# Attention weights split once and kept in DRAM, weight units with three row buffers and ScalarE's DMA queue

## The edit

- The split QKV weights of turns 0 to 3 are stored in DRAM (`w_dram`, 1.5 MB each). For turns 4 to 7, which need the same weights, the tile `w` is loaded from there ("wl") and the "w" pieces are left out.
- The "w" pieces that are left lie at slots 11, 13, 15 and 17 and no longer at 15 to 18.
- The weight units have three row buffers instead of two, with loads at other slots. The rounded unit has its own SBUF tile.
- The loads of down rows, the stores of turned gate/up units and the loads for `feed` are issued by ScalarE and no longer by SyncE. Turned down units are written straight to their place in SBUF; their way through DRAM (`wdT_dram`) is gone.
- The normalised attention output is written over `out_copy` and stored from there; the tile `attnT` is gone, and `copy_out` waits for the store before it.
- Embedding: six buffers for the hidden rows instead of three, and small tiles elsewhere.

```diff
     h_dram = nc.dram_tensor("h_scratch", (NT, P, D), F32, kind="Internal").ap()
     attnT_dram = nc.dram_tensor("attnT_scratch", (G, P, B * S), F32, kind="Internal").ap()
+    w_dram = nc.dram_tensor("w_scratch", (G, P, 3 * 2 * KC * P), F32, kind="Internal").ap()
     wguT_dram = nc.dram_tensor("wguT_scratch", (P, KC, 2 * I_FF), BF16, kind="Internal").ap()
-    wdT_dram = nc.dram_tensor("wdT_scratch", (I_FF, D), BF16, kind="Internal").ap()
...
-        wdT, srow, attn_in = parts(xT[:, :, :, :].rearrange("p a k n -> p (a k n)").bitcast(F32),
-                               NI * D // 2, NF * P, LOADS * KC * P)
-        wguT, woT = parts(late, KC * I_FF, KC * D)
+        wguT, attn_in = parts(xT[:, :, :, :].rearrange("p a k n -> p (a k n)").bitcast(F32),
+                              KC * I_FF, LOADS * KC * P)
+        wdT, woT, srow = parts(late, NI * D // 2, KC * D, NF * P)
...
-    unit_rounded = late[:, 3 * WIDE:4 * WIDE].bitcast(BF16).rearrange("p (u n) -> p u n", n=WIDE)
+    ROWS = 3
+    unit_rows = late[:, 0:ROWS * WIDE].rearrange("p (u n) -> p u n", n=WIDE)
+    unit_grid = late[:, ROWS * WIDE:(ROWS + 1) * WIDE]
...
-    W_SLOT = 15
+    W_SLOTS = [11, 13, 15, 17]
     FIRST_SCORES = 19
...
-    UNIT_AT = {"g": [{"load": -14, "max": 3, "bar": 8, "round": 11, "turn": 20},
-                     {"load": 4, "max": 9, "bar": 13, "round": 17, "turn": 28},
-                     {"load": 13, "max": 18, "bar": 20, "round": 50, "turn": 58}],
-               "d": [{"load": -14, "max": 3, "bar": 9, "round": 12, "turn": 20},
-                     {"load": 4, "max": 8, "bar": 14, "round": 17, "turn": 28},
-                     {"load": 13, "max": 18, "bar": 20, "round": 50, "turn": 58}]}
+    UNIT_AT = {"g": [{"load": -20, "max": 3, "bar": 8, "round": 11, "turn": 20},
+                     {"load": -16, "max": 5, "bar": 13, "round": 16, "turn": 28},
+                     {"load": 5, "max": 15, "bar": 20, "round": 50, "turn": 57}],
+               "d": [{"load": -20, "max": 3, "bar": 8, "round": 11, "turn": 20},
+                     {"load": -16, "max": 4, "bar": 13, "round": 16, "turn": 28},
+                     {"load": 5, "max": 15, "bar": 20, "round": 50, "turn": 57}]}
...
-            if ahead + 1 < TURNS:
-                for c in range(KC):
-                    half[W_SLOT + c].append((ahead + 1, "w", c))
+            if ahead + 1 < G:
+                for slot, c in zip(W_SLOTS, range(KC)):
+                    half[slot].append((ahead + 1, "w", c))
+            elif ahead + 1 < TURNS:
+                half[W_SLOTS[0]].append((ahead + 1, "wl", 0))
             if ahead == G - 1:
-                for c in range(KC):
-                    half[W_SLOT + c].append((None, "xh", c))
+                for slot, c in zip(W_SLOTS, range(KC)):
+                    half[slot + 1].append((None, "xh", c))
...
-                half[34].append((None, "feed", 0))
+                half[24].append((None, "feed", 0))
+                half[36].append((None, "feed", 1))
+                ORDER[i][40].append((None, "wo", 0))
...
+        def save_w(g):
+            freed(sp, *(NUMBER[g, "w", c] for c in range(KC)))
+            sp.dma_start(w_dram[g:g + 1, :, :].rearrange("a p n -> p (a n)"),
+                         w[:, :, :, :, :].rearrange("p y a k c -> p (y a k c)").bitcast(F32)
+                         ).then_inc(w_saved, 16)
+
+        def reload_w(i):
+
+            sp.wait_ge(work_made, NUMBER[i - 1, "v", NC - 1] + 1)
+            sp.wait_ge(w_saved, 16 * G)
+            g = i % G
+            sp.dma_start(w[:, :, :, :, :].rearrange("p y a k c -> p (y a k c)").bitcast(F32),
+                         w_dram[g:g + 1, :, :].rearrange("a p n -> p (a n)")).then_inc(w_loaded, 16)
 
         def prepare(i, kind, c, n):
             if kind in ("q", "k") and c == NC - 1:
                 stack_waits(sp, i, kind)
                 stack(sp, i % 2, "qk".index(kind))
             elif kind == "w" and c == KC - 1:
-                if i + 1 < TURNS:
+                if i + 1 < G:
                     load_w(i + 1)
+                save_w(i)
+            elif kind == "wl":
+                reload_w(i)
             elif kind == "th":
                 sp.wait_ge(h_made, c + 1)
                 sp.dma_start(h_dram[c:c + 1, :, :].rearrange("a p n -> p (a n)"), hid[:, c % HIDS, :]
                              ).then_inc(h_stored[c % HIDS], 16)
-            elif kind == "uload" and UNITS[c][0] == "down":
-                load_unit(c)
-            elif kind == "uturn":
-                store_unit(c, n)
...
-            if i >= 1:
-                pool.wait_ge(attn_stored[c], i * 16)
-            pool.tensor_tensor(attnT[:, c, :], out_copy[:, :], rdenom[:, :], ALU.mult
+            pool.tensor_tensor(out_copy[:, :], out_copy[:, :], rdenom[:, :], ALU.mult
...
-                    freed(pe, *(NUMBER[i, "w", k] for k in range(KC)))
+                    if i < G:
+                        freed(pe, *(NUMBER[i, "w", k] for k in range(KC)))
+                    else:
+                        pe.wait_ge(w_loaded, 16 * (i - G + 1))
...
+        def load_unit(k):
+            _, n, part = UNITS[k]
+            begin, end = PARTS[part]
+            if k >= ROWS:
+                act.wait_ge(unit_rounded_made, k - ROWS + 1)
+            act.dma_start(unit_rows[:, k % ROWS, 0:end - begin], w_down[n * P:(n + 1) * P, begin:end]
+                         ).then_inc(down_in[k % ROWS], 16)
+
+        def store_unit(k, n):
+            _, at, _ = UNITS[k]
+            freed(act, n)
+            act.dma_start(wguT_dram.rearrange("p k (y n) -> p (k y) n", y=2)[:, :, at * P:(at + 1) * P],
+                          unit_stage.rearrange("p (k c) -> p k c", c=P)).then_inc(unit_stored, 16)
+
+        def load_wo():
+
+            act.wait_ge(unit_stored, 16 * NI)
+            act.wait_ge(work_made, NUMBER[G - 1, "w", KC - 1] + 1)
+            act.dma_start(w_rows[:, :, :], w_out.rearrange("(t p) n -> p t n", p=P)).then_inc(wo_in, 16)
+
+        def load_feed():
+
+            wguT, _, _ = feed_weights
+            act.wait_ge(work_made, NUMBER[TURNS - 1, "v", NC - 1] + 1)
+            act.wait_ge(unit_stored, 16 * NI)
+            act.dma_start(wguT, wguT_dram).then_inc(feed_in, 16)
+            act.wait_ge(attn_stored[0], 16 * G)
+            for m in range(LOADS):
+                act.dma_start(attn_in[:, m, :, :], attnT_dram[:, :, m * P:(m + 1) * P].rearrange("g p n -> p g n")
+                              ).then_inc(feed_in, 16)
+
+        def load_scales():
+
+            _, _, srow = feed_weights
+            half = I_FF // 2
+            scales = wscale_dram.to_broadcast([P, NF * P])
+            act.wait_ge(wscale_stored, 16)
+            act.wait_ge(unit_rounded_made, NU)
+            act.dma_start(srow[:, 0:D], scales[:, 0:D]).then_inc(feed_in, 16)
+            for k in range(2):
+                for y in range(2):
+                    to, begin = D + (2 * k + y) * half, D + y * I_FF + k * half
+                    act.dma_start(srow[:, to:to + half], scales[:, begin:begin + half]).then_inc(feed_in, 16)
+
...
+                if c == 0 and i >= 1:
+                    act.wait_ge(w_saved, 16 * i)
...
-                if c >= 1:
-                    act.wait_ge(unit_stored, 16 * c)
-                act.activation(unit_stage[:, 0:unit_width(c)], work[u][:, :].bitcast(BF16)[:, 0:unit_width(c)],
-                               ACT.Copy).then_inc(work_free[u], 1)
+                if kind == "gu":
+                    act.wait_ge(unit_stored, 16 * at)
+                    act.activation(unit_stage, source, ACT.Copy).then_inc(work_free[u], 1)
+                    store_unit(c, n)
+                else:
+                    begin, end = (col // P for col in PARTS[part])
+                    act.wait_ge(x1_lo, KC)
+                    act.activation(feed_weights[1][:, begin:end, at * P:(at + 1) * P],
+                                   source.rearrange("p (k c) -> p k c", c=P), ACT.Copy).then_inc(work_free[u], 1)
+            elif kind == "wo":
+                load_wo()
+            elif kind == "feed":
+                (load_feed, load_scales)[c]()
             elif kind == "z":
                 act.wait_ge(work_made, n + 1)
                 act.activation(scale_rows[:, :], work[u][0:NF, 0:P], ACT.Copy).then_inc(work_free[u], 1)
@@ -903,7 +940,6 @@
                 act.wait_ge(work_made, n + 1)
                 if c == 0:
                     act.wait_ge(unit_rounded_made, NU)
...
-                    act.wait_ge(work_made, NUMBER[None, "uturn", NU - 1] + 1)
...
-                act.wait_ge(attn_made, i * NC + c)
+                act.wait_ge(attn_stored[1 - c], 16 * (i + c))
```

(71 more changed lines are left out.)

## The program it belongs to

```python
h = weight[x] + 2.0 * (lora_A[x] @ lora_B)
q, k, v = split(layernorm(h) @ W_qkv.T, 3)              # 16 heads of 32
att = softmax(causal(q @ k.T / sqrt(32)))
h = h + (att @ v) @ W_out.T
# quantised feed-forward: _fp8 rounds to float8_e4m3fn and back
Wr = W[:, idx]
w_scale = max(abs(Wr), axis=1) / 448
qw = _fp8(Wr / w_scale)                                 # for w_gate, w_up, w_down
t = silu(qlinear(layernorm(h), w_gate)) * qlinear(layernorm(h), w_up)
h = h + qlinear(t, w_down)
```

## The kernel as it stood

| | us |
|---|---|
| median of 3 runs (lowest, highest) | 964.43 (963.62, 966.39) |
| profiled execution: its own time | 961.19 |
| profiled execution: span | 959.4 |
| PE busy | 789.9 (82%) |
| PEld busy | 460.1 (48%) |
| DVE busy | 652.4 (68%) |
| ACT busy | 441.9 (46%) |
| POOL busy | 465.8 (49%) |
| mean granted TensorE clock | 0.892 of full speed |

### Profiler output for the unedited kernel

How to read it: one execution, slowest core, us unless ns; L and a number is a source line. 1 busy time by engine, 2 the same in 40 slices (tenths; PEclk the granted TensorE clock), 3 DMA queues, 4 the chain that set the end, 5 groups by cost and what they waited for, 6 DMA issues and landing times. The chain is left out here.

```text
span 959.4 us, 11849 instructions
## 1 busy us (share of the span) xinstructions
PE 789.9 (82%) x4230; PEld 460.1 (48%) x4245; DVE 652.4 (68%) x987; ACT 441.9 (46%) x623; POOL 465.8 (49%) x356
## 2 busy tenths in 40 slices
PE   5979998997997799799799799896828788898864
PEld 1535665464564456456456446543413444455431
DVE  6643847847757775685584674474725999999993
ACT  1212126535527523733643543533605777766752
POOL 6653023855765374394294284382102355565542
PEclk9976587997998799799699799897959999999996
DMA  5482135136136016315313313445202122210000
GB/s 158 133 202 84 34 81 129 27 96 165 23 79 174 24 40 146 85 36 127 105 35 85 85 33 79 98 173 188 66 12 76 34 67 67 66 45 12 23 26 30
DMA packets 59138, 77.91 MB, mean 81 GB/s; under 512 B 26526, under 2 KB 36920, under 8 KB 58952
## 3 DMA queue, kind: packets, MB, share of 16 engines
q1 hardware_dynamic: 52455, 58.67, 21.5%
q0 software_dynamic: 6624, 18.49, 7.6%
HBM read 34.78 MB, written 16.92 MB: 54 GB/s over the span
## 5 line engine op out<-in xcount | busy, mean ns | idle before, releaser
L395 POOL TENSOR_TENSOR attn_probs<-attn_probs 128x2048 f32<-128x2048 f32 (+3 forms) x70 | 228.9, 3270 | 136.0 <-ACT attn_probs L930 95.1
L1060 DVE TENSOR_REDUCE attn_part_max<-attn_work 128x1 f32<-128x512 f32 (+3 forms) x384 | 191.9, 546 | 51.8 <-PE attn_work L745 35.6
L930 ACT ACTIVATE attn_probs<-attn_scoresT 128x1024 f32<-128x1024 f32 (+1 forms) x192 | 152.1, 810 | 129.7 <-PE attn_scoresT L829 90.5
L745 PE MATMUL attn_work<-attn_k_stack,attn_q_stack 96*128 96x512 f32 (+3 forms) x384 | 151.4, 456 | 28.3 <-DVE attn_w L1035 15.9
L720 PE MATMUL attn_work<-xT,attn_w 128*128 128x512 f32 x576 | 149.1, 409 | 8.3 <-DVE attn_qk L1030 8.3
L826 PE MATMUL attn_scoresT<-attn_q_stack,attn_k_stack 98*128 98x512 f32 (+3 forms) x384 | 135.1, 427 | 10.0 <-DMA attn_q_stack<-attn_max_rows 7.4
L720 PEld LDWEIGHTS attn_work<-xT,attn_w 128*128 128x128 f32 x576 | 108.3, 194 | 40.0 <-DVE attn_qk L1030 10.3
L745 PEld LDWEIGHTS attn_work<-attn_k_stack,attn_q_stack 96*128 96x128 f32 x384 | 80.4, 219 | 94.0 <-issue 35.3
L1430 PE MATMUL feed_gu<-late,feed_xT 128*128 128x352 bf16 x512 | 83.5, 317 | 25.2 <-DVE feed_gu_sb L1332 25.2
L826 PEld LDWEIGHTS attn_scoresT<-attn_q_stack,attn_k_stack 98*128 98x128 f32 x384 | 77.1, 213 | 26.9 <-DMA attn_q_stack<-attn_max_rows 13.8
L783 PE MATMUL attn_outT<-attn_probs,attn_v 128*32 128x512 f32 (+3 forms) x768 | 86.4, 531 | 1.8 <-ACT attn_probs L930 1.1
(11 more groups left out here) (119 smaller groups left out, 1203.6 us busy)
## 6 DMA issues: line engine op xcount, KB each, us to landing
attn_q_stack<-attn_qk SPq DMA_DIRECT2D x96, 128.0 KB, 2.7
attn_k_stack<-attn_qk POOLq DMA_DIRECT2D x64, 128.0 KB, 4.7
w_rows<-in_L_attn_W_qkv_dram SPq DMA_DIRECT2D x8, 768.0 KB, 4.7
h_scratch<-attn_probs SPq DMA_DIRECT2D x16, 256.0 KB, 2.0
attn_k_stack<-attn_qk SPq DMA_DIRECT2D x32, 128.0 KB, 4.0
attnT_scratch<-attn_attnT SPq DMA_DIRECT2D x16, 256.0 KB, 2.4
xT<-attnT_scratch SPq DMA_DIRECT2D x16, 256.0 KB, 2.9
out_dram<-feed_y SPq DMA_DIRECT2D x16, 256.0 KB, 2.0
```

The lines of the kernel that those rows point to most:

```text
L395: eng.tensor_tensor(sums_at(s), sums_at(s), probs[:, PROBS_SLOT[s], :, 0:nq], ALU.add).then_inc(probs_added, 1)
L745: mm = pe.matmul(bank[:, 0:nk], q_stack[u][0:3 * HD, h, t * P:(t + 1) * P], k_stack[u][0:3 * HD, h, k0:k0 + nk], start=True, stop=not diag ...
L930: act.activation(probs[:, PROBS_SLOT[s], hp * 2:hp * 2 + 2, 0:nq], scoresT[hp][:, :, 0:nq], ACT.Exp, scale=SM_SCALE).then_inc(probs_made, 1)
L1060: dve.tensor_reduce(part_max[:, k0 // C, h, t:t + 1], work[u][:, 0:nk], AX_X, ALU.max, negate=True).then_inc(work_free[u], 1)
```

## Measured

The kernel now needs 3.1% less time.

| | before | after |
|---|---|---|
| median, us | 964.02 | 933.69 |
| lowest to highest, 4 runs each | 961.81 to 966.39 | 933.12 to 937.23 |
| ratio after / before (95% interval) | | 0.9693 (0.9659 to 0.9727) |
| profiled execution: time, span | 961.19, 959.4 | 933.17, 931.4 |
| mean granted clock | 0.892 | 0.910 |

The kernel became 30.3 us faster. The forecast was 940 us with a range of 924 to 958, so the time lies in the range.

What follows compares the result with a forecast made beforehand. TensorE, with stops, was taken to set the pace in the eight attention turns. 964.4 - 12.4 (matmul work) - 12.5 (stops) = 939.5 us; predicted 940 us, range 924 to 958.

Steps and rivals of the forecast that it cites:

- 12.4 us of matmul work, which stays saved: QKV weight splits of turns 4 to 7, taken away outright: 6.6 + 5.8 = 12.4 us of TensorE work saved.
- The stops should end mostly; I count a third, 12.5 us: TensorE's attention waits: third buffer, earlier loads and spread splits should end most; only a third counted, 12.5 us.
- the 38 us of waits that were named: TensorE's waits: 15.9 us for the split's subtraction, 14.1 for ScalarE's copy of a turned unit, 8.2 for V's.
- Closer work may run slower: Attention's densest stretch had clock 0.72 against 0.92 in another, so denser TensorE work may slow; no separate size.
- About 30 DMA issues move into ScalarE's order: DMA issues added to ScalarE's own order, at 0.6 us each as on SyncE; ScalarE was busy 35.26 of 85 us.
- a way to end slower: ScalarE's issues, 18 us, and waits delay exponentials and TensorE, outweighing the saving: about 975 us; chance of slower 0.09.
- Stored and loaded off the path: 1.5 MB stored in each of the first four turns, loaded in the last four, most of a turn to land.

Runs made afterwards that it cites:

- Four parts of the change: Kernel before plus stored split weights, three row buffers, new unit slots and new slots for the remaining splits; DMA stays on SyncE: 935.18 us, ratio 0.9747.

## Looking back

### Why the prediction was right, and which of its terms were not

**The main cause.** Two changes did it together, and neither gives the whole gain alone. The split of the QKV weights in four turns was replaced by a load of stored ones, and the pieces of the weight units have a new plan, with a third row buffer and new slots. The kernel before took 965.06 us, in the same set of runs as the next two. With the stored weights alone it took 962.41 us, 2.7 us less; with all of the change but the stored weights 947.93 us, 17.1 us less. Both together give 933.69 us, 30.3 us less than the kernel before in its own set (964.02 us), and 10.5 us of that is in neither part.

With the stored weights alone, the load of 1.5 MB went out 0.6 us ahead of the gathers of a unit's rows in turns 3 and 4. These landed after 7.5 to 7.9 us and no longer after 3.8 to 4.5 us. VectorE waited 3.8 and 3.7 us for them with its later work behind it, and in turn 4 TensorE 6.5 us behind VectorE. With the third buffer added and the remaining splits spread out, but the unit pieces still at the old slots, the gathers go out ahead of the load, that wait is gone, and turns 3 and 4 took 71.9 and 71.8 us and no longer 77.8 and 78.1. That kernel took 952.04 us. The new slots on top gave 935.18 us, 16.9 us less, of which 6.4 us lie in turn 6, where VectorE had waited 6.7 us for down rows. How the rest of the 16.9 us divides among the moved stages is open.

**"12.4 us of matmul work, which stays saved": mis-sized.** The trace has this busy time as forecast: the 48 transposes, 12.5 us busy in turns 2 to 5, are gone. But with them put back alone the kernel took 936.23 us, 2.5 us more than the changed kernel by the medians, whose intervals overlap. Its trace has 4.7 us more in those four turns: the transposes were busy 10.6 us, the other matmuls took 3.0 us less than without them, and TensorE was idle 2.9 us less. The busy time of a group ahead of which the engine waits is not what its removal saves. What the split cost in this kernel was mostly its other half, the copy on ScalarE and the subtraction on VectorE, with the banks they hold, and the load of raw weights: with the whole split back it took 947.93 us. The parts of this half were not taken apart.

**"The stops should end mostly; I count a third, 12.5 us": the direction was right, the stops named and the size were not.** In turns 2 to 5 TensorE's idle time fell by 7.9 us, from 44.6 to 36.7, and over the whole execution by 6.8 us; 12.5 us were forecast. With only 2.5 us for the transposes, about 28 of the 30.3 us came from what the sum had at 12.5: shorter waits, the elementwise half of the split and the clock. Of the 38 us of waits that were named, between 70 and 760 us, 11.9 us remained, but the wait for ScalarE's copy of V before it is turned rose from 0.8 to 15.5 us. The stop in the middle of a turn did not end. TensorE's stops for ScalarE's copy of a turned unit in turns 3, 4 and 5 were 4.9, 4.7 and 4.5 us. In the changed kernel, in the same turns, it waited 4.2, 4.5 and 5.2 us for ScalarE's copy of V. ScalarE stands in both behind the scale of a unit, which VectorE makes after four reciprocals; before the change VectorE also waited 1.8 us for the unit's rows. The timeline of turn 4 in the kernel before (start, duration, idle time before with its releaser):

```profile
453.19 3.37 DVE L1088 RECIPROCAL attn_rdenom<-attn_rdenom 128x128 f32<-128x128 f32 x4
...
458.39 0.82 DVE L997 TENSOR_REDUCE attn_row_max<-late 128x1 f32<-128x640 f32 x1 [1.83 <-DMA late<-in_L_ffn_w_down_dram]
...
459.95 0.94 ACT L886 ACTIVATE late<-late,attn_row_rscale 128x768 f32<-128x768 f32 x1 [4.91 <-DVE attn_row_rscale L1009]
...
462.73 0.90 PE L727 MATMUL attn_work<-identf,w_rows 128*128 128x128 f32 x3 [4.67 <-ACT w_rows L897]
```

and in the kernel after:

```profile
442.24 3.38 DVE L1125 RECIPROCAL attn_rdenom<-attn_rdenom 128x128 f32<-128x128 f32 x4
...
448.38 0.93 ACT L910 ACTIVATE late<-late,attn_row_rscale 128x768 f32<-128x768 f32 x1 [4.40 <-DVE attn_row_rscale L1046]
...
452.94 0.44 PE L711 MATMUL attn_work<-identf,attn_qk 128*128 128x128 f32 x1 [4.54 <-ACT attn_qk L882]
```

The end of that wait for rows did not end the stop: it only changed the piece that it is charged to. What the change shortened in this turn is mostly what came behind the stop.

**"Closer work may run slower": wrong.** It was argued from a stretch of 79.51 busy us in 84 at a clock of 0.72. The mean granted clock of the two profiled executions rose from 0.892 to 0.910, and in turns 2 to 5 from 0.90 to 0.94. Turn 4 of the kernel before and of the one after, as windows (us; busy us and instructions of PE, PEld, DVE, ACT, POOL; granted clock; DMA share; GB/s):

```profile
434.10:511.30 77.20, 67.63 (x385) 41.36 (x385) 49.10 (x85) 34.60 (x50) 41.26 (x23) 0.89 0.32 83
```

```profile
426.30:495.20 68.90, 61.07 (x373) 37.95 (x373) 48.22 (x81) 33.16 (x46) 41.98 (x23) 0.95 0.37 99
```

The turn is 8.3 us shorter, TensorE is busy for a larger share of it (89% and 88%), and the clock is higher. TensorE's idle time in the turn fell by 1.7 us and its busy time by 6.6 us. Of these, the 12 transposes had 3.5 us; the other 373 matmuls, the same in both, took 3.1 us less, which by this estimate is the share of the clock. The windows of 5 us at the stop and behind it, before:

```profile
459.00:464.00 5.00, 1.27 (x5) 1.18 (x6) 2.60 (x6) 4.02 (x7) 0.00 (x0) 0.81 0.01 3
464.00:469.00 5.00, 4.60 (x23) 2.84 (x21) 1.44 (x3) 4.97 (x9) 3.31 (x3) 0.50 0.73 208
469.00:474.00 5.00, 3.38 (x10) 1.87 (x11) 4.75 (x10) 1.54 (x3) 0.00 (x0) 0.50 0.47 157
474.00:479.00 5.00, 5.00 (x23) 2.52 (x20) 1.64 (x4) 4.00 (x5) 0.11 (x1) 0.50 0.17 39
479.00:484.00 5.00, 5.00 (x32) 2.32 (x31) 4.22 (x8) 2.63 (x3) 4.92 (x2) 0.98 0.02 3
```

and after:

```profile
446.00:451.00 5.00, 2.40 (x17) 1.17 (x15) 2.60 (x5) 2.59 (x4) 1.76 (x2) 0.92 1.07 237
451.00:456.00 5.00, 3.06 (x18) 2.17 (x19) 4.93 (x4) 3.37 (x7) 5.00 (x3) 0.50 0.87 314
456.00:461.00 5.00, 5.00 (x37) 3.56 (x35) 4.08 (x9) 4.72 (x7) 0.56 (x1) 0.90 0.16 56
```

The clock falls to 1.2 GHz (0.50) at the end of the stop in both. Before, with the split and its own waits behind the stop, it stays there for the stretches from 464 to 479 us. After, it is at that level from 451 to 456 us and back soon. An estimate from the granted clocks of the windows: 17 us of turn 4 at the low level before, and 7 us after. The Trainium skill, "TensorE: Matmul & The Clock Gate", section "HAM oscillation — how this bites in real kernels", tells of a matmul kernel in which the wait for data between batches of matmuls makes the next batch start at the low clock. This trace agrees: a stop of 4.5 to 4.7 us, not dense work, goes ahead of the fall.

**"About 30 DMA issues move into ScalarE's order" with a way to end slower: it did not come.** Four parts of the change with every such issue left on SyncE took 935.18 us, 1.5 us from the 933.69 us with them on ScalarE, so the queue neither costs nor gives much. The Trainium skill, "Trainium Kernel Development and Optimization", section "Key Constraints", says that DMAs issued from several engines run on the same 16 DMA engines and that spreading them only saves issue time on the sequencers. The 1.5 us agrees with it, though the two kernels also differ in the way of the down weights and the embedding buffers.

**"Stored and loaded off the path": only in part.** With each store made twice the kernel took 937.19 us, 3.5 us more, and its trace had the first turn start 3.0 us later; a store during the embedding seems to be on the path. The loads are not seen there in the changed kernel, but with two row buffers they made the gathers land late, as said above.

The forecast came out near partly by luck: one term was far too large (12.4 for 2.5 us) and the other too small (12.5 for the 28 us that are left), and what filled the second was in large part not the waits that it was made of.

### What to carry to other kernels

Before you book the busy time of removed work as a gain, look for the next wait in the same stretch and ask if it ends any earlier. Here the removed split was worth 2.7 us with two row buffers and the old slots, and 14.2 us with three and the new ones. When a large transfer takes the place of work, look for the small transfers issued just behind it that somebody waits for. An engine that executes in order needs its DMA issued far enough ahead of the instruction that waits for it, and the buffer count decides how early that may be. When the same stop stands in two traces under other names, compare its length and its time, not its label.

### What was not expected of the hardware

- After a stop of TensorE the granted clock stayed at half through the waits behind it: for the windows from 464 to 479 us before, in which TensorE was busy 4.60, 3.38 and 5.00 of 5 us, and only for 451 to 456 us after. With the stored weights alone it was at half from 466 to 481 us.
- Twelve transposes a turn, 2.7 us busy by the trace in which they were put back, cost about 0.6 us a turn by the timed runs (2.5 us over four turns).
- A store of 1.5 MB of SBUF took 6.2 us to land and the load back 8.3 us (medians of four each). Gathers of rows issued within 2 us behind such a load took 7.5 to 7.9 us to land, and 3.8 to 4.5 us at the same places without it.
